# Best-expert stages: results stored in slot order and gathered back in token order

## The chip, the cores and the metric

The kernel runs on one core of one Trainium2 chip. A core has five engines with a queue of instructions each: TensorE (PE; its weight loads stand as PEld), VectorE (DVE), ScalarE (ACT), GpSimd (POOL) and SyncE (SP). Transfers are issued from the queues of SP, ACT and POOL; indirect ones, whose rows are picked by a list of numbers in on-chip memory, are issued from POOL here. The metric is the device time of one execution, in microseconds, as the median of timed runs.

## The reference

The program is a network of eight layers on 4 x 1024 tokens of width 128. Each layer adds its result to x. The two layers that the change touches are the sixth and the eighth, both `_L1_ffn_ref` with the same weights: a router picks one of eight experts for each token, and the token goes through that expert's two matrix products alone.

```python
def _L1_ffn_ref(x, Wr, br, ln_g, ln_b, W1, b1, W2, b2):
    B, S, D, F, E = (4, 256, 128, 512, 8)
    xt = x.reshape(-1, x.shape[-1])
    router_probs = jax.nn.softmax(xt @ Wr + br, axis=-1)
    gates = jnp.max(router_probs, axis=-1, keepdims=True)
    idx = jnp.argmax(router_probs, axis=-1)
    onehot = jax.nn.one_hot(idx, E, dtype=xt.dtype)
    ...
    xn = (xt - mu) * jax.lax.rsqrt(var + LN_EPS) * ln_g + ln_b
    h = jnp.einsum('te,td,edf->tf', onehot, xn, W1) + b1[idx]
    h = jax.nn.relu(h)
    y = jnp.einsum('te,tf,efd->td', onehot, h, W2) + b2[idx]
    y = y * gates
    return y.reshape(tokens_shape + (y.shape[-1],))
...
    x = x + _L1_ffn_ref(_layernorm(x, axis=-1), L1_ffn_Wr, ...)   # sixth layer
    x = x + _L1_attn_b_ref(_layernorm(x, axis=-1), ...)
    x = x + _L1_ffn_ref(_layernorm(x, axis=-1), L1_ffn_Wr, ...)   # eighth layer
    return x
```

## The kernel before

The 4096 tokens are 32 tiles (TILES) of 128 tokens; four tiles (GT) are a group, and there are eight groups (GROUPS). The residual x stands on chip as S.x, token by token, one tile beside the other. The layers run one after the other; between two layers all engines meet. A best-expert stage (`best_expert_ffn`, once for layer six and once for layer eight) has two parts that follow each other in the queues of all engines.

`route_best` normalizes the tokens, takes the router's logits and gives each token a slot: the tokens of one expert get consecutive slots, and each expert's share is rounded up to whole tiles of 128 slots. So there can be up to 32 + 7 = 39 tiles of slots (FILLED_TILES), all of which are worked on. The normalized rows, the gate (1 over the sum of exponentials) and the residual of each token are written to x_rows in DRAM, in token order, 1040 bytes a token. One-hot products on TensorE turn "slot of a token" into "token of a slot"; from that, VectorE makes two lists: S.row_in, the row of x_rows for each slot (L2989), and S.row_out, the row of y_rows for its result (L2990). Slots without a token get a spare row behind the 4096 real ones (`unused`, L2988, and `spare_row`). POOL starts when row_out is written (`lists_made`) and x_rows is stored.

`expert_tiles` is the loop over the 39 tiles of slots.

- POOL (L3067 to 3081) issues the indirect transfers in one fixed order. For tile t it gathers the 128 rows that row_in names from x_rows into one of ten buffers xs (XS). From t = 8 (LAG) on, the scatter of tile t - 8 stands behind the gather of tile t: the 128 result rows of y go to the rows of y_rows that row_out names. The gather of tile t waits for the result of tile t - 10, the scatter of tile k for the result of tile k (`y_ready`). Eight more scatters stand at the end.
- TensorE transposes tile t (L3096, waits for the gather's landing), multiplies with the expert's first weights (L3105) and, two tiles later, with its second (L3117). In its order the transpose of tile t follows the second product of tile t - 4.
- ACT copies the transposed tile (L3144), copies the expert's weights to a fixed place (L3150) and makes half of the hidden layer (L3161). DVE makes the other half (L3209), adds the second bias (L3202, waits for L3117) and multiplies by the gate and adds the residual into y, one of eight buffers (L3219, YS; it waits until the buffer's scatter of eight tiles before has landed).
- `hand_back` (L3057), in the queues of SP and ACT, waits for all scatters. In the sixth layer it then fetches y_rows into S.x, four groups from SP and four from ACT (L3051); DVE takes the statistics of each group as it lands (`tile_stats`, L146, four bn_stats a group), and the next layer starts from them. In the eighth layer it copies y_rows to the output in DRAM, again four groups from SP and four from ACT (L3055), and SP waits for these.

So in POOL's queue, once tile 8 is reached, gathers and scatters alternate:

```python
        for t in range(FILLED_TILES + LAG):
            if t < FILLED_TILES:
                if t >= XS:
                    y_ready.wait(pool, t - XS)
                ...                                  # gather of tile t
            if t >= LAG:
                k = t - LAG
                y_ready.wait(pool, k)
                ...                                  # scatter of tile k
```

Of the kernel before, what the change touches and what calls it, by code (L numbers as in the profile page):

```python
# [4 lines left out]
F32 = mybir.dt.float32  # L5
BF16 = mybir.dt.bfloat16
I32 = mybir.dt.int32
ALU = mybir.AluOpType
# [3 lines left out]
P = 128  # L12
BATCH, SEQ, D = 4, 1024, 128
TOK = BATCH * SEQ
TILES = TOK // P
GROUP = 512
GROUPS = TOK // GROUP
GT = GROUP // P
PAIRS = GROUPS // 2
H, HD = 16, 8  # L20
E = 8
# [2741 lines left out]
def route_best(nc, S, space):  # L2763

    ctx, sb, sem, steps = space
# [14 lines left out]
    filled_f, base, ones = sb("filled_f", [P, E]), sb("base", [P, E]), sb("ones", [P, E])  # L2780
    slot_f, expert_f = sb("slot_f", [P, TILES]), sb("expert_f", [P, SLOT_TILES])
    reached = sb("reached", [P, SLOT_TILES, E - 1])
    slot, slot_tile, slot_row = sb("slot", [P, TILES], I32), sb("slot_tile", [P, TILES], I32), sb("slot_row", [P, TILES], I32)
    slot_row_f, count_up_b = sb("slot_row_f", [P, TILES]), sb("count_up_b", [P, P], BF16)
    hit = sb("hit", [P, TILES, SLOT_TILES], BF16)
    token = sb("token", [P, TILES, 2, SLOT_TILES], BF16)
    at_row = sb("at_row", [P, TILES, P], BF16)
    unused = sb("unused", [P, SLOT_TILES])
    shift2 = sb("shift2", [P, TILES])
    count_up, token_tile = sb("count_up", [P, P]), sb("token_tile", [P, TILES])  # L2790
    row_number, spare_row = sb("row_number", [P, 1]), sb("spare_row", [P, SLOT_TILES])
    (chain, bn, shifted, exp_done, masked, counted, var_ready, std_ready, shift2_ready, normed2, x_stored, placed,
     found, numbered) = [sem(n) for n in ("chain bn shifted exp_done masked counted rows_var_ready rows_std_ready shift2_ready normed2 "
                                "x_stored placed found numbered").split()]
# [4 lines left out]
    gates_placed, lists_made, experts_known = sem("gates_placed"), sem("lists_made"), sem("experts_known")  # L2799
# [71 lines left out]
    def gpsimd(pool):  # L2871
        nc.gpsimd.memset(S.rows[:, :, P + 1:WIDTH], 0.0).then_inc(gates_placed, 1)
        for out, pattern, base, step in ((S.expert_number, [[1, E]], 0, 0),
                                         (count_up, [[1, P]], 0, 0), (token_tile, [[P, TILES]], P, 0),
                                         (row_number, [[1, 1]], 0, 1),
                                         (spare_row, [[P, SLOT_TILES]], P + TOK, 1)):
            nc.gpsimd.iota(out[:], pattern=pattern, base=base, channel_multiplier=step,
                           allow_small_or_imprecise_dtypes=True).then_inc(numbered, 1)

# [33 lines left out]
    def vector(dve):  # L2913
# [24 lines left out]
        c = Chain(dve, chain)  # L2938
# [1 line left out]
        nc.vector.scalar_tensor_tensor(shift2[:], S.mean2[:], -1.0, S.rstd2[:], ALU.mult,  # L2940
                                       ALU.mult).then_inc(shift2_ready, 1)
        nc.vector.memset(ones[:], 1.0)
        dve.wait_ge(numbered, 5)
        nc.vector.tensor_copy(count_up_b[:], count_up[:])
        nc.vector.tensor_scalar(prefix_rest[:], S.prefix[:], -1.0, None, ALU.add).then_inc(rest_made, 1)
        l_mm.wait(dve, GROUPS - 1)
# [38 lines left out]
            op.then_inc(placed, 1)  # L2985
        dve.wait_ge(found, 1)
        at = ps[:, W_BANK, 0:SLOT_TILES]
        c.run(nc.vector.scalar_tensor_tensor(unused[:], at, 0.0, spare_row[:], ALU.is_equal, ALU.mult))  # L2988
        c.run(nc.vector.tensor_scalar(S.row_in[:], at, -float(P), 0.0, ALU.add, ALU.max))  # L2989
        nc.vector.scalar_tensor_tensor(S.row_out[:], at, -float(P), unused[:], ALU.add, ALU.add).then_inc(lists_made, 1)  # L2990
        c.run(nc.vector.tensor_tensor(reached[:], bcast(S.tile_start[:], E - 1),
                                      base[:, 1:E].rearrange("p (o e) -> p o e", o=1)
                                      .broadcast_to([P, SLOT_TILES, E - 1]), ALU.is_ge))
# [8 lines left out]
def expert_tiles(nc, S, space, route, out):  # L3002

    ctx, sb, sem, steps = space
# [3 lines left out]
    FILLED_TILES = TILES + E - 1  # L3008
    PAIRS_OF_TILES = (FILLED_TILES + 1) // 2
    XS, W1S, YS = 10, 4, 8  # L3010
    LAG = YS
    GATE, RESIDUAL = slice(P, P + 1), slice(WIDTH, WIDTH + P)
    XB, HB, YB = (0, 1), (2, 3, 4, 5), (6, 7)
    xs = sb("xs", [P, XS, WIDTH + P])
# [3 lines left out]
    y = sb("y", [P, YS, P])  # L3018
# [4 lines left out]
    out_stored = sem("out_stored")  # L3023
    fetched = [sem(f"fetched{g}") for g in range(GROUPS)]
    loaded = [sem(f"loaded{n}") for n in range(XS)]
    stored = [sem(f"stored{n}") for n in range(YS)]
# [17 lines left out]
    def x_of(g):  # L3044
        return S.x[:, g * GROUP:(g + 1) * GROUP]

    def rows_of(g):
        return S.y_rows[g * GROUP:(g + 1) * GROUP, :]

    def fetch_updated(eng, g):  # L3050
        eng.dma_start(x_of(g).rearrange("p (t d) -> p t d", d=D),  # L3051
                      rows_of(g).rearrange("(t p) d -> p t d", p=P)).then_inc(fetched[g], 16)

    def put_out(eng, g):
        eng.dma_start(out.rearrange("b t d -> (b t) d")[g * GROUP:(g + 1) * GROUP, :], rows_of(g)).then_inc(out_stored, 16)  # L3055

    def hand_back(eng, half):  # L3057

        for n, s in enumerate(stored):
            eng.wait_ge(s, 16 * len(range(n, FILLED_TILES, YS)))  # L3060
        for g in range(half, GROUPS, 2):
            if out is None:
                fetch_updated(eng, g)
            else:
                put_out(eng, g)

    def gpsimd(pool):  # L3067
        route.wait_for_rows(pool)
        for t in range(FILLED_TILES + LAG):
            if t < FILLED_TILES:  # L3070
                if t >= XS:
                    y_ready.wait(pool, t - XS)
                nc.gpsimd.indirect_dma_start(  # L3073
                    xs[:, t % XS, :], None, S.x_rows[:, :],
                    bass.IndirectOffsetOnAxis(ap=S.row_in[:, t:t + 1], axis=0)).then_inc(loaded[t % XS], 16)
            if t >= LAG:
                k = t - LAG
                y_ready.wait(pool, k)
                nc.gpsimd.indirect_dma_start(  # L3079
                    S.y_rows[:, :], bass.IndirectOffsetOnAxis(ap=S.row_out[:, k:k + 1], axis=0),  # L3080
                    y[:, k % YS, :], None).then_inc(stored[k % YS], 16)

    def sync(sp):
        hand_back(sp, 0)
        if out is not None:
            sp.wait_ge(out_stored, 16 * GROUPS)

    def tensor(pe):
# [47 lines left out]
    def scalar(act):  # L3136
        for s in (xsT_ready, w1_ready, upper_ready):
            s.open(act)
        route.wait_for_experts(act)

        def evacuate(t):
            x_mm.wait(act, t)
            h_mm.wait(act, t * 2 - 3)
            nc.scalar.activation(xsT[:, t % 2, :], ps[:, XB[t % 2], 0:P], ACT.Identity, bias=S.f1_lnb[:],  # L3144
                                 scale=S.f1_lng[:]).then_inc(xsT_ready.sem, 1)

        def fetch(t):
            e = expert(act, t)
            h_mm.wait(act, (t - W1S) * 2 + 1)
            nc.scalar.activation(w1[:, t % W1S, :], S.f1_w1[:, cols(e * F, F)],  # L3150
                                 ACT.Copy).then_inc(w1_ready.sem, 1)

        def step(front, back, ahead):
            new, next_ones = dict(tiles_of(front)), dict(tiles_of(ahead))
            for s in (0, 1):
                if s in new:
                    t = new[s]
                    h_mm.wait(act, t * 2)
                    y_mm.wait(act, t - 2)
                    for f in (0, 1):  # L3160
                        op = nc.scalar.activation(hT[:, s, f * P:(f + 1) * P], ps[:, HB[2 * s], f * P:(f + 1) * P],  # L3161
                                                  ACT.Relu, bias=b1[:, f, t:t + 1])
                    op.then_inc(upper_ready.sem, 1)
                if s in next_ones:
                    evacuate(next_ones[s])
                    fetch(next_ones[s])

        for t in (0, 1):
            fetch(t)
            evacuate(t)  # L3170
        act.wait_ge(b1_ready, 1)
        run(step)
        hand_back(act, 1)
        if out is None:
            deviation(act)

    def vector(dve):
# [44 lines left out]
        run(step)  # L3222
        if out is None:
            for g in range(GROUPS):
                dve.wait_ge(fetched[g], 16)
                last_stats = group_stats(nc, S, g)
            mean_and_rstd(dve, last_stats)

# [12 lines left out]
def best_expert_ffn(nc, S, out=None):  # L3241

    space = scope(nc)
    ctx, sb, sem, steps = space
    with ctx:
        S.rows = sb("rows", [P, TILES, WIDTH])
        S.mean2, S.rstd2 = sb("mean2", [P, TILES]), sb("rstd2", [P, TILES])
        S.row_in, S.row_out = sb("row_in", [P, SLOT_TILES], I32), sb("row_out", [P, SLOT_TILES], I32)
        S.tile_expert = sb("tile_expert", [P, SLOT_TILES], I32)
        S.expert_number = sb("expert_number", [P, E])  # L3250
        route = route_best(nc, S, space)
        S.expert_loads = []
        run_one_by_one(nc, route, expert_tiles(nc, S, space, route, out))


def program(nc, a, out):

    S = Shared()
    with ExitStack() as ctx:
        loads = []  # L3260

        def sb(name, shape, dt=F32):
            return ctx.enter_context(nc.sbuf_tensor(name, shape, dt))
# [54 lines left out]
        S.pick = sb("pick", [P, H * LATENT], BF16)  # L3318

        S.x_rows = nc.dram_tensor("x_rows", [TOK, WIDTH + D], F32)  # L3320
        S.y_rows = nc.dram_tensor("y_rows", [TOK + SLOT_TILES * P, D], F32)
        S.q_parts = nc.dram_tensor("q_parts", [BATCH, PARTS, H, HD, SEQ], BF16)
        S.k_parts = nc.dram_tensor("k_parts", [BATCH, PARTS, H, HD, SEQ], BF16)
        S.v_heads = nc.dram_tensor("v_heads", [HEADS, P, HD * SEQ // P], F32)
# [17 lines left out]
SLOT_TILES = 40  # L3342
# [62 lines left out]
```

## Time and profile before

| | us |
|---|---|
| median of three timed runs | 2993.91 (2986.31 to 2995.75) |
| span of the profiled execution | 3043.6 |
| first best-expert stage, indirect transfers | from 2073.3 to 2204.8 of the span |
| second best-expert stage, indirect transfers | to 3031.4 of the span |

The span runs from the first to the last instruction of one execution that the hardware profiler took; a timed run is without the profiler and holds the launch's own work around the span as well. What lies around the span isn't given for the profiled execution, so its own time is known as its span alone; the span is 49.7 us above the median of the timed runs.

In the profile, TensorE's rows cover 82% of the span, DVE's 75%, ACT's 62% and POOL's 40%. Those shares are averages over eight layers with different limits; the change touches the two stages of the table, which are about a tenth of the span, and they are read by themselves below. An indirect transfer's row on POOL is the time in which POOL issues it; the data lands later. A matmul's end in the profile is modelled, not observed.

### The profile page before, as it was taken

The page shows a single profiled execution, that of the slowest core. Times are in us where ns is not written, and L with a number is a line of the kernel's source. Part 1 is how long each engine was busy: PE and PEld are TensorE (multiplying, and loading weights), DVE is VectorE, ACT ScalarE, POOL GpSimd, SP SyncE. Part 2 cuts the span into 40 slices and gives each one's busy share as a digit, 9 for nine tenths or more (in the row PEclk, how much of TensorE's full clock was granted, in tenths as well). Part 3 has the DMA queues.
Part 4 walks back from the last instruction along what each step waited for, and adds up shares of the span by engine and source line. Part 5 has one row for each costly group of instructions (what it writes and reads, how often), then busy time and mean ns, then how long its engine had stood idle before and what let it go on. Part 6 is the DMA issues. An engine that isn't in the chain of part 4 may idle for free. (4 is left out here: it accounts for less than half of the span.)

```text
span 3043.6 us, 43434 instructions
## 1 busy us (share of the span) xinstructions
PE 2495.8 (82%) x13082; PEld 1107.6 (36%) x13254; DVE 2292.3 (75%) x4236; ACT 1887.0 (62%) x3760; POOL 1220.7 (40%) x1394
## 2 busy tenths in 40 slices
PE   6897899999998899969999999895746555565666
PEld 5543222222222444424444444485711111111466
DVE  7777888888888477866666666665369999999843
ACT  2213688888887421326666666414459999999743
POOL 2015434433335101638888888704522020200054
PEclk8999899999999999979999999997879999989678
DMA  4002322222233100732222222463221111110122
GB/s 100 1 1 89 93 74 74 74 74 75 74 114 103 45 1 1 257 128 88 87 82 84 85 87 92 140 202 79 56 76 42 43 43 43 45 40 31 46 67 75
DMA packets 193925, 229.11 MB, mean 75 GB/s; under 512 B 55824, under 2 KB 122128, under 8 KB 193248
## 3 DMA queue, kind: packets, MB, share of 16 engines
q1 hardware_dynamic: 158960, 193.15, 20.0%
q0 software_dynamic: 31360, 30.05, 4.0%
q10 hardware_dynamic: 3376, 3.15, 0.4%
q8 instruction: 109, 1.79, 0.2%
q14 instruction: 120, 0.98, 0.1%
HBM read 139.72 MB, written 87.95 MB: 75 GB/s over the span
## 5 line engine op out<-in xcount | busy, mean ns | idle before, releaser
L1350 DVE TENSOR_REDUCE neg_max<-ps 128x1 f32<-128x1024 f32 x512 | 601.9, 1219 | 99.8 <-PE ps L1243 92.1
L1323 ACT ACTIVATE prob<-ps 128x512 f32<-128x512 f32 x1024 | 556.3, 601 | 95.3 <-PE ps L1257 82.1
L2650 DVE TENSOR_REDUCE neg_max<-ps 128x1 f32<-128x1024 f32 x512 | 581.2, 1210 | 13.4 <-PE ps L2444 13.2
L2520 ACT ACTIVATE ps<-ps,neg_max 128x1024 f32<-128x1024 f32 x512 | 557.3, 1089 | 23.0 <-DVE neg_max L2650 22.1
L1530 POOL TENSOR_TENSOR acc<-acc,prob 128x512 f32<-128x512 f32 (+3 forms) x320 | 535.3, 1692 | 64.5 <-PE ps L1624 31.3
L1779 DVE CUSTOM_DVE_ANT_0 ps<-ps,mask_strip 128x512 f32<-128x512 f32 (+7 forms) x512 | 382.4, 776 | 221.7 <-PE ps L1598 221.7
L2444 PE MATMUL ps<-k_stack,q_stack 128*128 128x512 bf16 x1000 | 328.6, 414 | 240.9 <-ACT ps L2520 219.1
L1738 ACT ACTIVATE prob<-ps 128x512 f32<-128x512 f32 (+3 forms) x640 | 270.4, 474 | 210.0 <-PE ps L1612 149.7
L1257 PE MATMUL ps<-q_stack,k_stack 128*128 128x512 bf16 x946 | 293.6, 387 | 12.2 <-DMA k_low<-k_parts 5.1
L1267 PE MATMUL ps<-prob,v 128*32 128x512 f32 x2048 | 281.3, 621 | 3.7 <-ACT prob L1323 0.7
L2444 PEld LDWEIGHTS ps<-k_stack,q_stack 128*128 128x128 bf16 x1024 | 62.4, 99 | 502.2 <-ACT ps L2520 424.2
L1598 PE MATMUL ps<-k_stack,q_stack 72*128 72x512 bf16 (+3 forms) x768 | 214.9, 338 | 25.9 <-DVE neg_max L1779 13.7
L669 PE MATMUL ps<-f_wd,hT 128*128 128x512 f32 x512 | 227.3, 595 | 2.3 <-DVE other L808 2.3
L1624 PE MATMUL ps<-prob,v 128*64 128x512 f32 (+3 forms) x1280 | 228.0, 477 | 0.9 <-ACT prob L1738 0.9
L1608 PE MATMUL ps<-q_stack,k_stack 128*128 128x512 bf16 (+3 forms) x705 | 203.9, 325 | 1.1 <-ACT prob L1738 0.6
L1257 PEld LDWEIGHTS ps<-q_stack,k_stack 128*128 128x128 bf16 x1024 | 78.7, 97 | 322.8 <-ACT prob L1323 212.3
L1242 PE MATMUL ps<-k_stack,q_stack 64*128 64x512 bf16 x512 | 163.6, 392 | 24.2 <-DVE neg_max L1350 13.1
L1365 POOL TENSOR_TENSOR shift<-neg_max,zeros 128x8 bf16<-128x8 f32 x64 | 12.5, 195 | 418.8 <-DVE neg_max L1350 418.8
L1243 PE MATMUL ps<-k_low,q_low 64*128 64x512 bf16 x512 | 163.7, 392 | 0.0
L3117 PE MATMUL ps<-w_f_w,hT 128*128 x624 | 101.8, 315 | 55.6 <-ACT hT L3161 52.6
L669 PEld LDWEIGHTS ps<-f_wd,hT 128*128 128x128 f32 x512 | 94.9, 190 | 115.3 <-issue 108.1
L852 POOL TENSOR_TENSOR x_res<-x_res,other 128x128 f32<-128x128 f32 x64 | 29.7, 464 | 258.3 <-DVE other L808 258.3
(368 smaller groups left out, 3944.2 us busy)
## 6 DMA issues: line engine op xcount, KB each, us to landing
q_stack<-q_parts SPq DMA_DIRECT2D x576, 48.0 KB
k_stack<-k_parts SPq DMA_DIRECT2D x576, 48.0 KB
o_quads<-o_out SPq DMA_DIRECT2D x64, 256.0 KB
v<-v_wide SPq DMA_DIRECT2D x32, 512.0 KB
o_pairs<-o_out SPq DMA_DIRECT2D x64, 256.0 KB
num<-o_pairs SPq DMA_DIRECT2D x8, 2048.0 KB, 8.7
q_parts<-parts SPq DMA_DIRECT2D x24, 384.0 KB, 2.5
k_parts<-parts SPq DMA_DIRECT2D x24, 384.0 KB, 2.7
```

The lines of the kernel that those rows point to most:

```text
L669: op = nc.tensor.matmul(ps[:, YB + 2 * (k % 2) + half, :], hT[:, g % 2, f, k * P:(k + 1) * P], S.f0_wd[:, f, half * GROUP:(half + 1) * GROUP],
L1257: nc.tensor.matmul(ps[:, bank(n), :], ks[j.slot(4)][:, kt * P:(kt + 1) * P], qs[j.slot(4)][:, c * GROUP:(c + 1) * GROUP], start=True, stop ...
L1267: nc.tensor.matmul(ps[quad:quad + VW, OB, :], vs[j.slot(4)][:, :, kt], prob[:, n % RING, :], start=kt < 2, stop=kt >= KTS - 2).then_inc(pv ...
L1323: nc.scalar.activation(prob[:, m % RING, :], ps[:, bank(m), :], ACT.Exp).then_inc(exped.sem, 1)
L1350: nc.vector.tensor_reduce(neg_max[:, i.slot(2), m:m + 1], ps[:, first:first + 2, :].rearrange("p b n -> p (b n)"), AX.X, ALU.max, negate=T ...
L1530: op_of.tensor_tensor(sums, sums, weights(j, u, heads), ALU.add).then_inc(added_for(j, last).sem, 1)
L1624: nc.tensor.matmul(ps[h * VD:(h + 1) * VD, OB + c, offset(u):GROUP], v, weights(j, u, h), start=kt == 0, stop=kt == (c + 1) * GROUP // P - ...
L1738: nc.scalar.activation(weights(j, u, h), ps[:, bank(t, j.c), offset(u):GROUP], ACT.Exp).then_inc(exped.sem, 1)
L1779: nc.vector.tensor_tensor_reduce(row, row, S.mask_strip[:, SEQ - width:SEQ], scale=-1.0, scalar=-MASKED, op0=ALU.add, op1=ALU.min, accum_o ...
L2444: op = nc.tensor.matmul(ps[:, bank, :], qs[n % 4][:, qt * P:(qt + 1) * P], ks[n % 4][:, c * GROUP:(c + 1) * GROUP], start=True, stop=True)
L2520: nc.scalar.activation(s, s, ACT.Exp, bias=neg_max[:, n % 2, qt:qt + 1], accum_out=sums[:, cols(n * KTS + qt, 1)]).then_inc(summed.sem, 1)
L2650: nc.vector.tensor_reduce(neg_max[:, n % 2, qt:qt + 1], ps[:, first:first + 2, :], AX.XY, ALU.max, negate=True).then_inc(maxed.sem, 1)
```

## The change

In the loop, the results are no longer scattered to token order. SP stores each tile of y as it stands, in slot order, to y_slots in DRAM (39 x 128 rows) with a plain transfer of 64 KB, as soon as `y_ready` says that it is made. POOL's queue holds the 39 gathers of the loop; behind them POOL waits for all stores and issues 32 more indirect gathers, one for each tile of tokens, that pick the rows of y_slots by the slot of each token (`slot`, which `route_best` has always computed and which now is kept as S.slot) into S.x. In the eighth layer the output is then stored from S.x, group by group, by SP alone, each store when its group's four gathers have landed. `row_out`, `unused` and `spare_row` go, and `lists_made` is released by row_in. ACT hands nothing back any more.

```diff
@@ route_best, vector
-        c.run(nc.vector.scalar_tensor_tensor(unused[:], at, 0.0, spare_row[:], ALU.is_equal, ALU.mult))
-        c.run(nc.vector.tensor_scalar(S.row_in[:], at, -float(P), 0.0, ALU.add, ALU.max))
-        nc.vector.scalar_tensor_tensor(S.row_out[:], at, -float(P), unused[:], ALU.add, ALU.add).then_inc(lists_made, 1)
+        nc.vector.tensor_scalar(S.row_in[:], at, -float(P), 0.0, ALU.add, ALU.max).then_inc(lists_made, 1)
@@ expert_tiles
-    LAG = YS
...
-    def fetch_updated(eng, g):
-        eng.dma_start(x_of(g).rearrange("p (t d) -> p t d", d=D),
-                      rows_of(g).rearrange("(t p) d -> p t d", p=P)).then_inc(fetched[g], 16)
+    def gather_input(t):
+        nc.gpsimd.indirect_dma_start(
+            xs[:, t % XS, :], None, S.x_rows[:, :],
+            bass.IndirectOffsetOnAxis(ap=S.row_in[:, t:t + 1], axis=0)).then_inc(loaded[t % XS], 16)
+
+    def gather_updated(t):
+        nc.gpsimd.indirect_dma_start(
+            S.x[:, t * P:(t + 1) * P], None, S.y_slots[:, :],
+            bass.IndirectOffsetOnAxis(ap=S.slot[:, t:t + 1], axis=0)).then_inc(fetched[t // GT], 16)
 
     def put_out(eng, g):
-        eng.dma_start(out.rearrange("b t d -> (b t) d")[g * GROUP:(g + 1) * GROUP, :], rows_of(g)).then_inc(out_stored, 16)
-
-    def hand_back(eng, half):
-
-        for n, s in enumerate(stored):
-            eng.wait_ge(s, 16 * len(range(n, FILLED_TILES, YS)))
-        for g in range(half, GROUPS, 2):
-            if out is None:
-                fetch_updated(eng, g)
-            else:
-                put_out(eng, g)
+        eng.wait_ge(fetched[g], 16 * GT)
+        eng.dma_start(out.rearrange("b t d -> (b t) d")[g * GROUP:(g + 1) * GROUP, :]
+                      .rearrange("(t p) d -> p t d", p=P),
+                      x_of(g).rearrange("p (t d) -> p t d", d=D)).then_inc(out_stored, 16)
 
     def gpsimd(pool):
         route.wait_for_rows(pool)
-        for t in range(FILLED_TILES + LAG):
-            if t < FILLED_TILES:
-                if t >= XS:
-                    y_ready.wait(pool, t - XS)
-                nc.gpsimd.indirect_dma_start(
-                    xs[:, t % XS, :], None, S.x_rows[:, :],
-                    bass.IndirectOffsetOnAxis(ap=S.row_in[:, t:t + 1], axis=0)).then_inc(loaded[t % XS], 16)
-            if t >= LAG:
-                k = t - LAG
-                y_ready.wait(pool, k)
-                nc.gpsimd.indirect_dma_start(
-                    S.y_rows[:, :], bass.IndirectOffsetOnAxis(ap=S.row_out[:, k:k + 1], axis=0),
-                    y[:, k % YS, :], None).then_inc(stored[k % YS], 16)
+        for t in range(FILLED_TILES):
+            if t >= XS:
+                y_ready.wait(pool, t - XS)
+            gather_input(t)
+        for n, s in enumerate(stored):
+            pool.wait_ge(s, 16 * len(range(n, FILLED_TILES, YS)))
+        for t in range(TILES):
+            gather_updated(t)
 
     def sync(sp):
-        hand_back(sp, 0)
+        for t in range(FILLED_TILES):
+            y_ready.wait(sp, t)
+            sp.dma_start(S.y_slots[t * P:(t + 1) * P, :], y[:, t % YS, :]).then_inc(stored[t % YS], 16)
         if out is not None:
+            for g in range(GROUPS):
+                put_out(sp, g)
             sp.wait_ge(out_stored, 16 * GROUPS)
@@ scalar
-        hand_back(act, 1)
@@ vector
-                dve.wait_ge(fetched[g], 16)
+                dve.wait_ge(fetched[g], 16 * GT)
```

## Rows read from the trace of the kernel before

**Rows 1.** The page's first line.

```profile
span 3043.6 us, 43434 instructions
```

**Rows 2.** Both loops: stretch, length, busy (count) of PE, PEld, DVE, ACT, POOL; clock, DMA.

```profile
2073.00:2204.00 131.00, 95.98 (x663) 92.93 (x663) 48.52 (x166) 60.21 (x156) 75.57 (x78) 0.83 0.22 59
...
2898.00:3031.00 133.00, 95.43 (x684) 90.98 (x680) 49.96 (x174) 60.07 (x156) 75.83 (x78) 0.84 0.22 59
```

**Rows 3.** POOL's two lines: shortest/median/longest in ns, first and last start.

```profile
L3079 POOL DMA_INDIRECT y_rows<-y,row_out x78: 967/987/999, 2089.3 to 3030.4; - x78
...
L3073 POOL DMA_INDIRECT xs<-x_rows,row_in x78: 942/970/1112, 2073.3 to 3012.4; - x78
```

**Rows 4.** Order of time, first loop's start: start, length (us), engine, line, idle before.

```profile
2072.85 0.20 DVE L2990 SCALAR_TENSOR_TENSOR row_out<-ps,unused 128x40 int32<-128x40 f32 x1
...
2077.28 0.94 POOL L3073 DMA_INDIRECT xs<-x_rows,row_in  x1 [0.30 <-issue]
...
2079.45 0.47 PE L3096 MATMUL ps<-ident,xs 128*128 128x128 f32 x1 [0.79 <-DMA xs<-x_rows,row_in]
...
2083.51 0.94 POOL L3073 DMA_INDIRECT xs<-x_rows,row_in  x1 [0.30 <-issue]
...
2089.26 1.00 POOL L3079 DMA_INDIRECT y_rows<-y,row_out  x1 [4.81 <-DVE y L3219]
...
2090.17 0.27 PE L3096 MATMUL ps<-ident,xs 128*128 128x128 f32 x1
...
2090.56 0.98 POOL L3073 DMA_INDIRECT xs<-x_rows,row_in  x1 [0.31 <-issue]
...
2093.96 0.27 PE L3096 MATMUL ps<-ident,xs 128*128 128x128 f32 x1
```

**Rows 5.** Waits in the first loop: who, for whom, us in total, times, longest.

```profile
ACT hT L3161 <- DMA v_wide<-acc: 38.0, 9, 4.6
...
POOL y_rows L3079 <- DVE y L3219: 36.5, 16, 4.8
```

**Rows 6.** Order of time, one stretch of the first loop.

```profile
2102.56 1.91 PE L3117 MATMUL ps<-w_f_w,hT 128*128 x8
...
2105.54 0.97 POOL L3073 DMA_INDIRECT xs<-x_rows,row_in  x1 [0.30 <-issue]
...
2107.89 0.62 ACT L3161 ACTIVATE hT<-ps,b 128x128 f32<-128x128 f32 x2 [3.73 <-PE ps L3105]
2107.91 0.29 DVE L3202 TENSOR_TENSOR biased<-ps,w_f_b_row 128x128 f32<-128x128 f32 x1 [4.23 <-PE ps L3117]
...
2109.25 0.98 POOL L3079 DMA_INDIRECT y_rows<-y,row_out  x1 [2.74 <-DVE y L3219]
```

**Rows 7.** Order of time, end of the first best-expert stage.

```profile
2195.33 0.27 PE L3096 MATMUL ps<-ident,xs 128*128 128x128 f32 x1
...
2202.52 0.35 DVE L3219 SCALAR_TENSOR_TENSOR y<-biased,xs 128x128 f32<-128x128 f32 x1
...
2203.80 0.97 POOL L3079 DMA_INDIRECT y_rows<-y,row_out  x1 [0.30 <-issue]
2206.21 2.01 SPq L3051 DMA_DIRECT2D x_res<-y_rows  x4
...
2215.09 1.64 DVE L146 BATCH_NORM_STATS2 tile_stats<-x_res 128x6 f32<-128x128 f32 x8 [0.46 <-DMA x_res<-y_rows]
```

**Rows 8.** Transfers: what, queue, count, KB each, median us from issue to landing.

```profile
x_rows<-rows SPq DMA_DIRECT2D x16, 264.0 KB, 4.1
...
r_sums<-last_sums SPq DMA_DIRECT2D x1, 64.0 KB, 3.5
```

**Rows 9.** Order of time, end of the second best-expert stage.

```profile
3030.44 0.97 POOL L3079 DMA_INDIRECT y_rows<-y,row_out  x1 [0.30 <-issue]
3032.84 2.50 SPq L3055 DMA_DIRECT2D out<-y_rows  x4
```

**Rows 10.** Waits of SP's queue from 3000 us on.

```profile
SPq L870 <- DMA out<-y_rows: 7.0, 1, 7.0
```

More of the change, by code:

```diff
@@ L2782, in route_best @@
     reached = sb("reached", [P, SLOT_TILES, E - 1])
-    slot, slot_tile, slot_row = sb("slot", [P, TILES], I32), sb("slot_tile", [P, TILES], I32), sb("slot_row", [P, TILES], I32)
+    slot = S.slot
+    slot_tile, slot_row = sb("slot_tile", [P, TILES], I32), sb("slot_row", [P, TILES], I32)
     slot_row_f, count_up_b = sb("slot_row_f", [P, TILES]), sb("count_up_b", [P, P], BF16)
@@ L2787, in route_best @@
     at_row = sb("at_row", [P, TILES, P], BF16)
-    unused = sb("unused", [P, SLOT_TILES])
     shift2 = sb("shift2", [P, TILES])
     count_up, token_tile = sb("count_up", [P, P]), sb("token_tile", [P, TILES])
-    row_number, spare_row = sb("row_number", [P, 1]), sb("spare_row", [P, SLOT_TILES])
+    row_number = sb("row_number", [P, 1])
     (chain, bn, shifted, exp_done, masked, counted, var_ready, std_ready, shift2_ready, normed2, x_stored, placed,
@@ L2874, in gpsimd @@
                                          (count_up, [[1, P]], 0, 0), (token_tile, [[P, TILES]], P, 0),
-                                         (row_number, [[1, 1]], 0, 1),
-                                         (spare_row, [[P, SLOT_TILES]], P + TOK, 1)):
+                                         (row_number, [[1, 1]], 0, 1)):
             nc.gpsimd.iota(out[:], pattern=pattern, base=base, channel_multiplier=step,
@@ L2942, in vector @@
         nc.vector.memset(ones[:], 1.0)
-        dve.wait_ge(numbered, 5)
+        dve.wait_ge(numbered, 4)
         nc.vector.tensor_copy(count_up_b[:], count_up[:])
@@ L3045, in x_of @@
         return S.x[:, g * GROUP:(g + 1) * GROUP]
-    def rows_of(g):
-        return S.y_rows[g * GROUP:(g + 1) * GROUP, :]
-    def fetch_updated(eng, g):
-        eng.dma_start(x_of(g).rearrange("p (t d) -> p t d", d=D),
-                      rows_of(g).rearrange("(t p) d -> p t d", p=P)).then_inc(fetched[g], 16)
-    def put_out(eng, g):
-        eng.dma_start(out.rearrange("b t d -> (b t) d")[g * GROUP:(g + 1) * GROUP, :], rows_of(g)).then_inc(out_stored, 16)
-    def hand_back(eng, half):
-        for n, s in enumerate(stored):
-            eng.wait_ge(s, 16 * len(range(n, FILLED_TILES, YS)))
-        for g in range(half, GROUPS, 2):
-            if out is None:
-                fetch_updated(eng, g)
-            else:
-                put_out(eng, g)
+    def gather_input(t):
+        nc.gpsimd.indirect_dma_start(
+            xs[:, t % XS, :], None, S.x_rows[:, :],
+            bass.IndirectOffsetOnAxis(ap=S.row_in[:, t:t + 1], axis=0)).then_inc(loaded[t % XS], 16)
@@ L3247, in best_expert_ffn @@
         S.mean2, S.rstd2 = sb("mean2", [P, TILES]), sb("rstd2", [P, TILES])
-        S.row_in, S.row_out = sb("row_in", [P, SLOT_TILES], I32), sb("row_out", [P, SLOT_TILES], I32)
+        S.row_in, S.slot = sb("row_in", [P, SLOT_TILES], I32), sb("slot", [P, TILES], I32)
         S.tile_expert = sb("tile_expert", [P, SLOT_TILES], I32)
@@ L3320, in program @@
         S.x_rows = nc.dram_tensor("x_rows", [TOK, WIDTH + D], F32)
-        S.y_rows = nc.dram_tensor("y_rows", [TOK + SLOT_TILES * P, D], F32)
+        S.y_slots = nc.dram_tensor("y_slots", [(TILES + E - 1) * P, D], F32)
         S.q_parts = nc.dram_tensor("q_parts", [BATCH, PARTS, H, HD, SEQ], BF16)
```

## The prediction

> **What bounds the kernel now.** The page comes first: a span of 3043.6 us [rows 1], against a median of 2993.91 us over the three timed runs (2986.31 to 2995.75). The profiled execution is thus 49.7 us longer than the median, although a timed run also holds what lies around the span. That difference matters below.
>
> The two best-expert stages are next, by stretches of time. Their loops over 39 tiles take about 131 and 133 us, GpSimd (POOL) is busy for 76 us of each with its 78 indirect transfers, and TensorE's rows cover 96 and 95 us [rows 2]. The view by line says that one indirect transfer holds POOL for 0.97 us as a gather and 0.99 us as a scatter [rows 3]. The order of time shows that they never follow each other closer than about 0.3 us: six gathers start from 2077.28 to 2083.51, five intervals of 1.25 us, and the first scatter is followed by a gather 1.30 us later [rows 4]. So 39 gathers and 39 scatters need 39 x 1.28 + 39 x 1.29 = 100 us when POOL never waits. TensorE's own pace is in the same group: the transposes of tiles 6 and 8 start at 2090.17 and 2093.96, so a whole tile takes 1.90 us. Before tile t's transpose may run, gather t must have landed, and in the queue gather t+1 stands behind scatter t-8. Each tile needs a gather and a scatter, 2.57 us of POOL, against 1.90 us of TensorE. POOL's queue bounds the loop.
>
> The rest of the 131 us is in the waits: POOL waited 36.5 us in 16 waits for a result y, while ACT waited 38.0 us in nine waits that the profile puts on transfers of v_wide, a tensor that this stage doesn't touch [rows 5]. One such stretch in order of time: the products of L3117 from 2102.56 are over at 2104.47, yet DVE's addition, which waits for just these, starts at 2107.91, ACT beside it at 2107.89, and POOL gets its y at 2109.25 [rows 6]. TensorE's release arrives 3.4 us late, some 2.4 us after the start of the last gather before it (2105.54). The nine waits of ACT are such stretches, one about every 10 us, for three tiles.
>
> Are these late releases in the timed runs too? Undisturbed, the first stage's loop would go so. The first scatter starts at 2089.26 [rows 4]; 30 scatters and 29 gathers behind it put gather 38 at 2089.26 + 30 x 1.29 + 29 x 1.28 = 2165.1. Nine more scatters put the last one at 2166.4 + 8 x 1.29 = 2176.7, where the profile has 2203.80 [rows 7]: 27.1 us less. Two stages give 54.2 us, and 3043.6 - 54.2 = 2989.4, which leaves 4.5 us of the median for what lies around the span. I know no other row that would give 50 us back, so I take the late releases to belong to the profiled execution, and the timed loop to be POOL's 100 us and little more. The Trainium skill (NOTIFIC — the notification-queue block, section 7.1) says that the block which writes out trace records holds its producers back when its inner pipeline is full, rather than lose a record there. By that rule an engine could be late in a profiled execution alone; no run here shows that block.
>
> **The change part by part, first stage.** Steps stand in the profile's times with the late releases taken out after 2089.26, for before and after alike.
>
> *Lists.* `unused` and `row_out` go. Row_out takes 0.20 us at 2072.85, `unused` is an instruction of the same size, and the lists are released after row_in instead, so the first gather comes some 0.4 us earlier [rows 4]. Gain 0.4 us.
>
> *Loop.* POOL keeps 39 gathers, 39 x 1.25 = 49 us, spread over the loop. A gather waits for y of ten tiles before, 19 us of TensorE time, against at most 3.4 us from issue to use (gather 2 starts at 2076.02 by the interval above, and its transpose runs at 2079.45 [rows 4]). TensorE becomes the bound. From tile 6 at 2090.17 to tile 38 are 32 x 1.90 = 60.8 us, so transpose 38 is at 2151.0. From transpose 38 to the end of the last y are 7.5 us now (2195.33 to 2202.87 [rows 7]), all gathers being in by then. The last y ends at 2158.5. Before, undisturbed, gather 38 of 2165.1 lands 2.4 us later, and 2167.5 + 7.5 gives 2175.0. The loop gains 16.5 us.
>
> *Stores on SP.* SP waits for y_ready of each tile; queued behind are only later stores and, in the second stage, the output, so the wait costs nobody else. The buffer has 8 places, 15 us at 1.90 us a tile; that hides a landing of some 3 us. Without that cover it would be paid once a tile. Only the last store is in the open. Such a store isn't in the trace of before. The last scatter, which brings the same 64 KB from y to DRAM, starts at 2203.80 and has landed when the fetch starts at 2206.21, 2.4 us [rows 7]; the only 64 KB store of sums from SP took 3.5 us [rows 8]. I take 2.4, by the same data, and keep 3.5 as the upper end.
>
> *Gathers back.* POOL waits for every store and then issues 32 gathers. Neither the 39 gathers of the loop nor TensorE hide them: nothing else is left to run. The first starts at 2158.5 + 0.1 + 2.4 + 0.2 = 2161.2, the 32nd 31 x 1.25 later, at 2200.0. A row is 512 B instead of 1040 B, but a scatter of 512 B rows holds POOL no shorter than a gather of 1040 B [rows 3], so 1.25 us stands as the lower end, 1.30 us as the upper. It lands 2.4 us later, at 2202.4, and the last four bn_stats, 0.8 us by the row of eight at 2215.09 [rows 7], end at 2203.2. The earlier 28 hide between the gathers.
>
> *What falls away.* Now the last scatter at 2203.80 is followed by a fetch of 2 MB by eight transfers on SP and ACT, and the last stats end at 2216.73 [rows 7], 12.9 us after. Undisturbed that is 2176.7 + 12.9 = 2189.6. So the first stage becomes 2203.2 - 2189.6 - 0.4 = 13.2 us longer: it gains 16.5 in the loop and pays some 30 behind it.
>
> **Second stage.** The same to the landing of the last gather, 2202.4 - 2089.3 = 113.1 us after the first scatter of now. Then SP issues the last group's store (0.1), which must land: 4.1 us by the 264 KB row, 3.5 us as the lower end [rows 8]. Now the span ends 13.2 us after the last scatter (3030.44 to 3043.6 [rows 9]); SP's four issues end at 3035.34, its wait for the output is 7.0 us [rows 9, 10], and 1.3 us follow. After: 113.1 + 0.1 + 4.1 + 1.3 = 118.6. Before: 87.4 (2176.7 - 2089.3) + 13.2 = 100.6. That is 18.0 - 0.4 = 17.6 us. ACT's share of the output goes to SP; its eight stores are 5 us apart behind the gathers, so only the last counts.
>
> **Sum.** 13.2 + 17.6 = 30.8 us. Against the profiled execution freed of late releases: 2989.4 + 30.8 = 3020.2 us of span; with the 4.5 us around it, 3025 us, or 2993.9 + 30.8.
>
> **A rule against this sum.** POOL's queue is the loop's bound [rows 2, 3]. The Trainium skill (Perfetto Trace Analysis, section DMA Optimizations) advises giving inputs to one issuing engine and outputs to another, and balancing transfers over the engines where descriptor generation binds. That is the loop's part of this change, and the rows agree with it there. The rule would give the gain alone if the 32 gathers back found cover; the mechanism is in the fourth rival.
>
> **The rivals.**
> 1. *The late releases are in the timed runs* (faster). Then the last y moves from 2202.9 to 2158.5, 44.4 us, and with the lists 44.8; the tail from the last y to the last stats grows from 13.9 to 44.7 us, to the span's end from 14.1 to 49.4 (the last y ends 0.9 us ahead of the last scatter's start). Net -14.0 and -9.5: 2970 us. It decides if more than about 15.4 of the 27.1 us a stage are real. For it: the waits are in the trace, and go with the scatters. Against it: the median lies below the span by just their sum. Chance 0.12. A real part of about 15 us a stage, within 9 us of no change (0.3%, about what a measurement here can tell), gets 0.05.
> 2. *The loop isn't bound by POOL in the timed runs*, so nothing is gained there: 30.8 + 33.0 = 63.8, 3058 us. For it: indirect transfers may issue faster unprofiled. Against it: the timed span would then be some 33 us shorter than the 2989 that fits. Chance 0.04.
> 3. *The gathers back go one at a time*, each waiting for its landing of 2.4 us: 31 x 1.15 more a stage, 3096 us. Against it: the five intervals of 1.25 us with landings up to 3.4 us behind [rows 4]. Chance 0.02.
> 4. *The gathers back are covered*, so that only the loop's gain is left: 2 x 16.9 off, 2960 us. POOL's wait for all stores and the stats' wait for the gathers speak against it. Chance 0.01.
>
> **How the numbers follow.** The forecast, 3025 us, has 0.76. Its own range: loop pace 1.80 to 2.00 us a tile (3.2 us a stage either way), gathers 1.30 us apart (+1.6), last store 3.5 us (+1.1), final store 3.5 us (-0.6 once), a small part of the late releases real (-4 a stage): 3010 to 3037. To leave out no more than 2 in 10, the range reaches down through the cases of a partly real lateness: 2985 to 3040. Faster by over 0.3%: 0.12 + 0.01 = 0.13; within: 0.05; slower: 0.76 + 0.04 + 0.02 = 0.82.
>
> **What would show it.** In the profile after: POOL idle between gathers in the loop; transposes about 1.9 us apart; no indirect transfer from the last gather in until the last store has landed; then 32 gathers at 1.25 us, with four bn_stats to every four gathers between them; some 45 us from the last y to the last stats. Loops near 85 us in the profile would bear out TensorE as the bound, while the time then tells whether the late releases counted before: a time near 2970 with that same tail makes rival 1 right. Gathers under 1 us apart, or a last y later than 100 us after the first gather, would break the sum.

## The result, and the profile after

The change makes the kernel slower. The kernel after takes 3023.3 us (median of four runs, 3020.1 to 3026.6) against 2992.2 us before, a ratio of 1.0104 with a 95% interval of 1.0091 to 1.0116, or 31 us (27 to 35). Forecast were 3025 us and 30.8 us more. The intervals in this document leave out one execution, of half_back, that took 8047 us.

The page's first line of the kernel after gives a span of 3024.6 us [rows 1]. Both of its best-expert stages by stretches of time, the loop up to the last y and then what follows, columns as in [rows 2]:

```profile
2074.50:2159.00 84.50, 77.16 (x663) 76.41 (x663) 50.49 (x165) 64.28 (x158) 38.29 (x39) 0.93 0.35 93
2159.00:2203.50 44.50, 0.00 (x0) 0.00 (x0) 6.94 (x32) 0.00 (x0) 30.20 (x32) 0.53 0.19 49
2891.80:2975.60 83.80, 76.39 (x663) 75.64 (x663) 50.78 (x165) 62.69 (x156) 38.37 (x39) 0.94 0.36 93
2975.60:3024.60 49.00, 0.00 (x0) 0.00 (x0) 0.00 (x0) 0.00 (x0) 30.19 (x32) 0.52 0.33 87
```

In the loop TensorE's rows now fill 77 of 84.5 us, and POOL is busy for 38 instead of 76 us [rows 2]. Behind it stand 44.5 and 49.0 us in which TensorE and ScalarE have no row at all, while POOL issues its 32 gathers. Both halves can be followed in the order of time of the first stage (columns as in [rows 4]; L3044 gathers into the loop, L3087 transposes, L3209 makes y, L3049 gathers back):

```profile
2074.54 1.09 POOL L3044 DMA_INDIRECT xs<-x_rows,row_in  x1 [37.70 <-DVE row_in L2987]
...
2090.59 0.34 DVE L3209 SCALAR_TENSOR_TENSOR y<-biased,xs 128x128 f32<-128x128 f32 x1
2090.75 0.27 PE L3087 MATMUL ps<-ident,xs 128*128 128x128 f32 x1
2091.20 0.94 POOL L3044 DMA_INDIRECT xs<-x_rows,row_in  x1 [0.95 <-DVE y L3209]
2092.65 0.27 PE L3087 MATMUL ps<-ident,xs 128*128 128x128 f32 x1
...
2151.42 0.27 PE L3087 MATMUL ps<-ident,xs 128*128 128x128 f32 x1
2158.61 0.35 DVE L3209 SCALAR_TENSOR_TENSOR y<-biased,xs 128x128 f32<-128x128 f32 x1
2161.39 0.94 POOL L3049 DMA_INDIRECT x_res<-y_slots,slot  x1 [18.05 <-DMA y_slots<-y]
2162.64 0.94 POOL L3049 DMA_INDIRECT x_res<-y_slots,slot  x1 [0.31 <-issue]
...
2200.09 0.94 POOL L3049 DMA_INDIRECT x_res<-y_slots,slot  x1 [0.30 <-issue]
2202.67 0.87 DVE L146 BATCH_NORM_STATS2 tile_stats<-x_res 128x6 f32<-128x128 f32 x4 [4.21 <-DMA x_res<-y_slots,slot]
2209.09 0.92 PEld L201 LDWEIGHTS ps<-w_a_wkvT,ident 128*128 128x128 f32 x3 [51.33 <-issue]
```

One tile is 1.90 us (2090.75 to 2092.65), and POOL waits some 0.95 us for y ahead of each gather from the eleventh on: TensorE sets the pace. When the first gather back starts, POOL has been idle for 18.05 us; the 32 gathers take 38.70 us from the first start to the last, 1.25 us apart.

### The profile page after: what moved, and what is told of

The parts are those of the page before. It is cut to its first block and busy times, and to the rows that moved or that the text cites. A ratio compares the mean times of both kernels' runs of the same rounds, so it can differ in the third digit from the quotient of the medians.

```text
span 3024.6 us, 43476 instructions
## 1 busy us (share of the span) xinstructions
PE 2462.9 (81%) x13082; PEld 1081.2 (36%) x13254; DVE 2297.3 (76%) x4232; ACT 1891.9 (63%) x3760; POOL 1204.1 (40%) x1378
## 5 line engine op out<-in xcount | busy, mean ns | idle before, releaser
L796 DVE SCALAR_TENSOR_TENSOR x_res<-ps,comb,x_res 128x128 f32<-128x128 f32 x256 | 88.0, 344 | 58.7 <-PE ps L669 58.1
```

## The experiments

Two things behind the forecast can't be seen in these two traces: that the loop of before, without the late releases [rows 6], is as long as worked out, and that loop and tail weigh what they seem to in the timed runs as well. A (the prediction): the timed loop of before is bound by POOL, gains some 17 us a stage and pays some 30 behind it. B: the late releases are in the timed runs, and the tail costs as much more. C: neither part is that large.

### before_again

No edit: the kernel before, profiled a second time.

> The kernel before, unchanged, profiled a second time. If the late releases of TensorE belong to the profiled execution of this kernel (theory A), they come again: a span of 3030 to 3055 us, ACT waiting on v_wide some 9 times in each best-expert loop, loops of about 131 us, while the timed runs stay at 2986 to 2996. If they were an accident of that one execution, the span is near 2988 and the loops near 104 us from the first gather to the last scatter (2073.3 to 2176.7 in the undisturbed sum).

Measured: 2999.3 us in that one run. The page's first line:

```profile
span 2997.3 us, 43434 instructions
```

The order of time of the first stage, its first gather, first and last scatter, last stats and the next layer's first weight load:

```profile
2079.52 1.09 POOL L3073 DMA_INDIRECT xs<-x_rows,row_in  x1 [37.51 <-DVE row_out L2990]
...
2094.61 1.00 POOL L3079 DMA_INDIRECT y_rows<-y,row_out  x1 [2.70 <-DVE y L3219]
...
2183.19 0.97 POOL L3079 DMA_INDIRECT y_rows<-y,row_out  x1 [0.30 <-issue]
...
2194.61 1.65 DVE L146 BATCH_NORM_STATS2 tile_stats<-x_res 128x6 f32<-128x128 f32 x8 [0.20 <-DMA x_res<-y_rows]
...
2200.61 2.63 PEld L201 LDWEIGHTS ps<-w_a_wkvT,ident 128*128 128x128 f32 x7 [19.55 <-issue]
```

The waits of ACT and POOL in its loop, as in [rows 5]:

```profile
ACT hT L3161 <- PE ps L3105: 24.4, 26, 2.8
...
POOL y_rows L3079 <- DVE y L3219: 5.1, 6, 2.7
```

From the first gather to the last scatter are 103.7 us; the sum had 103.4 (2073.3 to 2176.7), and the first profile 130.5. POOL waits 5.1 us for y instead of 36.5, and no wait of ACT stands on v_wide [rows 5]. The late releases were thus not in the timed runs, but neither do they belong to profiling this kernel: they came in that one execution alone, and A's own expectation of a second long span is refuted. Why they came is open; the rule on trace records that the prediction cites from the Trainium skill (NOTIFIC — the notification-queue block, section 7.1) is shown by no run here.

The granted clock, which the sum ahead of the result didn't look at, went with them. The loop here in the columns of [rows 2], then two stretches of the first profile:

```profile
2079.50:2183.20 103.70, 84.92 (x663) 79.04 (x663) 50.72 (x165) 62.88 (x156) 77.00 (x78) 0.94 0.27 75
```

```profile
2114.80:2118.30 3.50, 0.00 (x0) 0.00 (x0) 0.31 (x2) 0.33 (x2) 1.54 (x2) 1.00 0.32 91
2118.50:2121.50 3.00, 2.66 (x12) 2.67 (x13) 1.91 (x8) 2.34 (x7) 1.86 (x2) 0.50 0.06 22
```

The same 663 products fill 84.92 us here, at a clock of 0.94, and 95.98 us in the first profile, at 0.83 [rows 2]. In the stretches shown, TensorE's products were over at 2114.71 and the next engine was released at 2117.97, with the clock still full (2.4 GHz); when TensorE went on after this idle time, it stood at its lower level (1.2 GHz). So by these records the fall came behind the lateness and didn't make it, but it made that execution's products slower as well: the 27 us that the sum took out a stage aren't lateness alone. How much each makes the trace doesn't tell.

Against this trace the change can be read piece by piece (us, start to start or to the end named):

| | before again | after | difference |
|---|---|---|---|
| up to the first gather | 2079.5 | 2074.5 | -5.0 |
| first gather to the last stats' end | 116.7 | 129.0 | +12.3 |
| from there to the next layer's first weight load | 4.35 | 5.55 | +1.2 |
| from there to the second stage's first gather | 680.3 | 682.8 | +2.5 |
| second stage, first gather to the end | 116.4 | 132.7 | +16.3 |

The two stages and the 1.2 us make 29.8 us. Of the change, the first and the fourth line hold the shorter lists alone: from the end of the product that they are made from to the first gather are 0.99 us before and 0.52 after, in both stages, or 0.5 us less each. That leaves 28.8 us. The rest of these two lines is no effect of the change: in the ten profiles that there are, the first gather starts anywhere from 2072.3 to 2079.5.

### loop_alone and tail_alone

loop_alone, on the kernel after, with the `hand_back` of before, which reads y_slots:

```diff
-        for n, s in enumerate(stored):
-            pool.wait_ge(s, 16 * len(range(n, FILLED_TILES, YS)))
-        for t in range(TILES):
-            gather_updated(t)
...
+        hand_back(sp, 0)
...
+        hand_back(act, 1)
```

> Only the loop of the change: SP stores y in slot order, and the eight transfers of the kernel before then bring the first 4096 rows of y_slots into x or the output as they lie. The 32 gathers back are left out, so the tokens come in the wrong order. Theory A (before's timed loop is bound by POOL at 2.57 us a tile, late releases in the profiled execution alone): the last store starts 18.1 us earlier than the undisturbed last scatter, with the lists 18.5, twice 37: 2955 us. Rival B (late releases in the timed runs too, and the gathers back dearer than the trace says, by as much): 45.2 + 0.4 a stage, 2901 us. Rival C (the timed loop is not bound by POOL, and the tail is that much cheaper): 2985 to 2992 us.

tail_alone, on the kernel after (the list `row_out` is the slot's own number):

```diff
+            if t >= LAG:
+                k = t - LAG
+                y_ready.wait(pool, k)
+                nc.gpsimd.indirect_dma_start(
+                    S.y_slots[:, :], bass.IndirectOffsetOnAxis(ap=S.row_out[:, k:k + 1], axis=0),
+                    y[:, k % YS, :], None).then_inc(stored[k % YS], 16)
...
-        for t in range(FILLED_TILES):
-            y_ready.wait(sp, t)
-            sp.dma_start(S.y_slots[t * P:(t + 1) * P, :], y[:, t % YS, :]).then_inc(stored[t % YS], 16)
```

> Only the tail of the change: POOL scatters in the loop as in the kernel before, but with a list that is the slot's own number, so the rows go to y_slots in slot order; then the 32 gathers back and the output from x as after. Theory A: undisturbed last scatter 2176.7, landed 2179.1, gathers from 2179.3 to 2218.1, last stats 2221.3 against 2189.6, and in the second stage 35.9 more: 31.7 + 35.9 = 68 us, 3060 us. Rival B (both parts large): about 3114 us. Rival C (both parts small): about 3025 us. By A, loop_alone and tail_alone add up to the change: 3060 + 2955 - 2992 = 3023.

Measured: loop_alone 2950.3 us, ratio 0.9861 (0.9847 to 0.9876), 37 to 46 us less; tail_alone 3070.2 us, ratio 1.0251 (1.0237 to 1.0266), 71 to 80 us more. B (2901 and 3114) and C (about 2990 and 3025) are both out; A fits the loop within 5 us and misses the tail by 10. The sum of the parts is 3027.9, against 3023.3. What the tail has too much is in tail_alone's trace. Order of time at the end of the first stage:

```profile
2221.79 0.95 POOL L3052 DMA_INDIRECT x_res<-y_slots,slot  x1 [0.30 <-issue]
2224.32 0.87 DVE L146 BATCH_NORM_STATS2 tile_stats<-x_res 128x6 f32<-128x128 f32 x4 [4.19 <-DMA x_res<-y_slots,slot]
2233.97 4.33 PEld L201 LDWEIGHTS ps<-w_a_wkvT,ident 128*128 128x128 f32 x12 [56.24 <-issue]
```

The waits of SP's queue from 3000 us on:

```profile
SPq L870 <- PEq L870: 5.2, 1, 5.2
SPq L870 <- DMA out<-x_res: 1.9, 1, 1.9
```

The stats are over at 2225.19, and TensorE begins 8.8 us later instead of 4.35; at the end of the kernel all stores have landed, and SP still waits 5.2 us in the meeting of all engines (L870). The profile puts that on TensorE's queue, which had long been done. What is late is POOL: its drain, the last instruction of its queue in a stage. The drain rows of L870 on POOL (its length three times, in ns, and its start), end of the second stage: half_back (next section), after, before again, tail_alone.

```profile
L870 POOLq DRAIN  x1: 17701/17701/17701, 2957.4 to 2957.4; - x1
```

```profile
L870 POOLq DRAIN  x1: 20827/20827/20827, 3002.7 to 3002.7; - x1
```

```profile
L870 POOLq DRAIN  x1: 8287/8287/8287, 2984.0 to 2984.0; - x1
```

```profile
L870 POOLq DRAIN  x1: 24004/24004/24004, 3043.2 to 3043.2; - x1
```

They end at 2975.1, 3023.5, 2992.3 and 3067.2, that is 4.56, 5.87, 6.43 and 9.05 us after the end of POOL's last transfer's row (from the trace's unrounded times). The stages hold 55, 71, 78 and 110 indirect transfers: 0.082 us for each. (loop_alone, with 39, lies above that line, at 4.5 and 4.8 us; its last gather lands late, 2.8 and 3.2 us after its row, and the drain ends 1.6 us behind that landing.) Of before's 6.4 us nothing showed, since the fetch and the output end later; where POOL's transfers come last, the drain is what the engines wait for. So tail_alone pays 4.4 and 5.2 us that the expectation didn't have, less some 2 us by which its last store lands sooner than the 4.1 us allowed: 7.6 of the 10; the rest is open. It also goes with the parts' sum being 4.6 us too high: 110 transfers are settled there and 71 after, at 0.082 us each 3.2 us more a stage.

### after_drain

A test of that reading, on the kernel after, in POOL's idle 18 us:

```diff
             gather_input(t)
+        pool.drain()
         for n, s in enumerate(stored):
```

> The kernel after with one more drain on POOL, between the last gather of the loop and its wait for the stores, where POOL is idle for 18 us. Nothing is left out. Theory D: at the end of a stage POOL's drain settles about 0.082 us for every indirect transfer that it issued since its last drain (it ends 4.56 us after the last of 55 transfers, 5.87 after 71, 6.43 after 78, 9.05 after 110), and in the kernel after this is the last thing the other engines wait for. Then the new drain settles 39 transfers inside the idle time, the drain at the end of the stage only 32 and ends some 2.6 us after the last gather back instead of 5.87. TensorE's first instruction of the seventh layer follows the last stats by 4.3 us instead of 5.6, and the end of the span the last gather back by 2.0 us less, 5.9 instead of 7.9: 3.2 us in all, 3020 us, ratio to the kernel before 1.009. Rival: the drain pays for something else (all transfers of the stage, whenever they are settled); then it still ends 5.87 us after the last transfer, and the time stays at 3023.

Measured: 3019.2 us, ratio to before 1.0088 (1.0075 to 1.0101). POOL's drain at the end of the second stage:

```profile
L870 POOLq DRAIN  x1: 17894/17894/17894, 2996.9 to 2996.9; - x1
```

And, in the order of time, the last stats of the first stage and the next layer's first weight load:

```profile
2199.78 0.87 DVE L146 BATCH_NORM_STATS2 tile_stats<-x_res 128x6 f32<-128x128 f32 x4 [4.19 <-DMA x_res<-y_slots,slot]
...
2205.01 4.77 PEld L201 LDWEIGHTS ps<-w_a_wkvT,ident 128*128 128x128 f32 x12 [50.19 <-issue]
```

The drain ends at 3014.75, 2.92 us after the last transfer instead of 5.87, TensorE starts 4.36 us after the stats, and the span ends 6.1 us after the last gather's start instead of 7.9. The trace bears theory D out. The time agrees with its 3020 us; but the intervals of the two kernels overlap, so by the time alone the gain isn't shown.

### half_back

On the kernel after, each group waiting for two gathers:

```diff
-        for t in range(TILES):
+        for t in range(0, TILES, 2):
             gather_updated(t)
```

> The kernel after with every second of the 32 gathers back left out (16 a stage), so half of the tiles of x keep their old rows. Theory A (each gather back is in the open and costs the distance of the issues, 1.25 us): 2 x 16 x 1.25 = 40 us less than after, 2983 us, a ratio of 0.997 to the kernel before. If the landings or the statistics bound the tail instead of POOL's issues, less than 20 us are gained: over 3003 us. If each gather costs more in the timed runs than in the trace (rival B: some 60 us a stage for 32), 60 us are gained: 2963 us.

Measured: 2979.5 us, ratio 0.9949 (0.993 to 0.9969), 44 us less than after. The first and the last of the 16 gathers of the first stage:

```profile
2158.67 0.94 POOL L3049 DMA_INDIRECT x_res<-y_slots,slot  x1 [18.06 <-DMA y_slots<-y]
...
2177.40 0.94 POOL L3049 DMA_INDIRECT x_res<-y_slots,slot  x1 [0.30 <-issue]
```

They are 1.25 us apart here too (18.73 us in 15 intervals), so 32 gathers are 40 us; the drain no longer shows either (1.2 us ahead of the seventh layer, and SP's last wait for it 0.2 instead of 2.0). The 16 gathers less a stage and the drain make 43 us of the 44: every gather back is in the open.

### before_third and after_second

Both kernels get, in the loop from tile 8 on, one more gather a tile into a buffer that nobody reads (lines of the edit are left out at the dots):

```diff
...
+                    nc.gpsimd.indirect_dma_start(
+                        extra[:, t % 4, :], None, S.x_rows[:, :],
+                        bass.IndirectOffsetOnAxis(ap=S.row_in[:, t:t + 1], axis=0)).then_inc(extra_in[t % 4], 16)
```

> The kernel before with a third indirect transfer a tile on POOL: from tile 8 on, each gather is issued a second time into a buffer that nobody reads. Nothing is left out. Theory A (POOL's queue is full in the timed loop): 31 x 1.28 = 39.7 us a stage more, 79 in all, 3071 us, ratio 1.027. Rival C (POOL has room in the timed loop, about 0.6 us a tile or more): at most 2 x 31 x 0.65 = 40 us more, under 3032 us.

> The kernel after with a second gather a tile in the loop, from tile 8 on, into a buffer that nobody reads: as many indirect transfers in the loop as there were before, without a scatter. Nothing is left out. Theory A: POOL needs 2.5 us a tile again and becomes the bound; gather 38 starts 68 x 1.25 = 85 us after the first, at 2159.5, its y is there at 2169.6 instead of 2158.9: 11 us a stage, 22 in all, 3045 us, ratio 1.018. If TensorE's 1.90 us a tile were not what POOL's room is measured against (rival C): no change, 3023. Its profile also tells what makes TensorE's releases late in the profiled execution: if it is the number of indirect transfers, the waits of ACT on v_wide come again (some 5 to 9 a stage) and the span is some 30 to 50 us above the timed runs; if it is the scatters, they don't come and the span is that of the timed runs.

Measured: before_third 3067.6 us, ratio 1.0245 (1.0224 to 1.0265), 74 us more than before, where 79 were expected and C allowed 40: POOL's queue is full in the timed loop of before. after_second 3061.1 us, 38 us above after where 22 were expected. Its waits in the first loop:

```profile
DVE hT L3207 <- PE ps L3104: 29.5, 29, 4.1
ACT hT L3160 <- PE ps L3104: 20.4, 20, 2.8
...
PE ps L3095 <- DMA xs<-x_rows,row_in: 12.2, 10, 3.9
```

TensorE waits for gathers again, which it did in 3 places after, and the last y is 14.9 us later, not 11: one early gather held POOL for 2.17 us, and the last took 4.7 us to land. With 102 transfers the drain shows 2.5 us more behind each stage. From the first gather to the last stats and to the end of the kernel the two stages are 33.1 us longer than after's; the rest of the 38 is that first drain and the start. No wait on v_wide came back. The expectation wanted to tell from that what makes the releases late; it can't, since before_again has even more transfers in its loop, half of them scatters, and no late release either.

### early_gathers

The kernel before, with POOL's one idle place filled:

```diff
-    XS, W1S, YS = 10, 4, 8
+    XS, W1S, YS = 13, 4, 8
-    LAG = YS
+    LAG = 12
```

> The kernel before with 13 input buffers instead of 10 and the scatters 12 tiles behind the gathers instead of 8, so that four more gathers run ahead of the first scatter, in the 4.81 us in which POOL waits for the first y. Nothing is left out. Theory A (POOL's queue bounds the timed loop): about 4.8 us less a stage, 9.6 in all, 2982 us, ratio 0.997. Rival C (not bound by POOL): no change, 2992 us, ratio 1.000. A last scatter that is later although more gathers are ahead would speak against both.

Measured: 2986.1 us (12 runs), ratio 0.9981 (0.9972 to 0.9989): 3 to 8 us faster than before, the one version with the whole computation that beats both kernels. First gather, first and last scatter of the first stage:

```profile
2073.53 1.09 POOL L3073 DMA_INDIRECT xs<-x_rows,row_in  x1 [38.72 <-DVE row_out L2990]
...
2089.99 1.00 POOL L3079 DMA_INDIRECT y_rows<-y,row_out  x1 [0.30 <-issue]
...
2172.36 0.97 POOL L3079 DMA_INDIRECT y_rows<-y,row_out  x1 [0.31 <-issue]
```

The first scatter no longer waits for y, and from the first gather to the last scatter are 98.8 us against 103.7 in before_again: 4.8 us, the number expected, but in part by luck: in before_again the first scatter waits 2.70 us, not 4.81. Less idle time on POOL makes 3.2 us of it, and 1.6 are shorter rows, most of it one gather of 2.19 us in before_again that takes 0.96 here. In the second stage 3.6 us less are idle. That is 6.9 us in all, and the timed runs give 6.5. That the kernel gains what POOL no longer idles bears out that its queue was the bound.

## Why the prediction was right

*What bounds the loop.* Right: POOL before (before_third, early_gathers, and 103.7 us where the sum had 103.4), TensorE after, at 1.90 us a tile as taken from [rows 4]. After's first gather starts 1.2 us later in its profile than before's, so times are compared as distances from it: the transpose of tile 38 came after 76.9 us, forecast 77.7 (2151.0 - 2073.3), the end of the last y after 84.4, forecast 85.2.

*The late releases.* Right in what counted for the sum, that they are not in the timed runs: rival 1's 2970 us is out, and rival 2 with it. The reason given was too wide. They belong to one execution, not to profiling: the spans of the later runs are 2.0 us below their times, profiled ones included (3024.6 of 3026.6 after), so the 4.5 us put around the span should have been 2.0. Nor was lateness alone in the 27.1 us: TensorE's clock was lower as well. The sentence ahead of the prediction that a timed run is without the profiler doesn't fit that either. Freed of the releases, before's span of 2989.4 with 2.0 us gives 2991.4, within 1 us of the median of 2992.2.

*The stores on SP.* Hidden, as forecast. The view by line after has them landing in 1.5 us:

```profile
L3073 SPq DMA_DIRECT2D y_slots<-y x78: 319/320/333, 2089.1 to 2975.6; - x78
...
DMA to landing us min/median/max: 1.5/1.5/2.8
```

The term taken was 2.4 us, from a scatter; from the end of the last y to the first gather back were 2.4 us in all, forecast 2.7.

*The gathers back.* Right: 38.7 us from the first to the last, forecast 38.8, and the last stats' end 3.45 us after the last one's start, forecast 3.2; pipelined, in the open. Rivals 3 and 4 fall here.

*The sum.* Met, in part by luck. Counted from the first gather, without the lists, the first stage is 12.3 us longer, forecast 13.6, and the second 16.3, forecast 18.0. Loop and tail were both taken too small, errors that work against each other in the difference. Up to the end of the last y the stages gain 18.3 and 19.4 us (102.7 and 103.1 before again, 84.4 and 83.7 after), where the forecast had 16.5. Behind it they pay 30.6 and 35.7, where it had 30.1 and 34.5. What the sum didn't have at all is POOL's drain: 1.2 us ahead of the seventh layer, and 2.0 at the end, where it took the place of a last store that landed about 2 us sooner than the 4.1 taken. These two cancel as well. The lists give 0.5 us a stage, forecast 0.4. All in all the traces have 28.8 us, against 30.8 forecast and 27 to 35 measured.

## What to carry to other kernels

Work that is taken off a full queue gains only down to the next bound (here from 2.57 to 1.90 us a tile, 18 to 19 us a stage); what is put behind the loop instead costs its whole length, so cost the two separately and ask what else could run beside the second. Before moving work off a full queue, look for the places where it idles: three more buffers and a later scatter beat the rebuilt hand-back. When a profiled span doesn't fit the timed runs, profile the same kernel again before explaining it.

## What the runs showed of the hardware

With 55 to 110 indirect transfers since the drain before it, POOL's drain at the end of a stage took 0.082 us for each, ending 4.6 us after the last row with 55 transfers and 9.05 us with 110; after_second and before_third, with 102 and 109, fit with 8.40 and 8.97 us. With fewer it took more for each: 2.9 us with 32, 4.5 to 4.8 with 39. An earlier drain in idle time takes its share away. What POOL does in it no trace here shows. The Trainium skill (Perfetto Trace Analysis, section DMA Instruction — SWDGE (GPSIMD)) says that such a transfer's row ends when its descriptors are written, not when the data has moved; the rows of the gathers back agree (0.94 us a row, landing 2.5 us after the start in the median). Landings alone don't explain the drain, since they don't grow with the count.

The rest of the kernel, from TensorE's first load of the seventh layer to the second stage's first gather, took 678 to 683 us in the ten profiles, whose kernels differ there by the lists alone (some 0.5 us). A difference below 5 us outside the changed stages is therefore not evidence from one profile.
